# Layer norm statistics of four rows: a hand-written combination in place of four aggregation instructions

## The edit

`bn_stats` leaves six numbers of a row, the count, mean and sum of squared deviations of each of its two halves. The four aggregations (one for each row) and the two operations on their results go. In their place DVE combines the halves of all four rows at once: sum and difference of the two means and the sum of the two squared deviations (three operations), then the negated mean and a quarter of the squared difference (two), then the variance plus epsilon (one), with a drain ahead of each of the three parts. In `d1` and `d2a`, where the negated mean and the variance used to follow a step later, all is now done in the same step, with two more drains in each step; in the other stages it is one more drain. The hidden layer's normalisation adds the negated mean where it subtracted the mean.

```diff
-        mv = sb("mv", [P, 3, 4, K, 2])
+        both = sb("both", [P, 3, 4, K])
...
-                def halves(n):
+                def pairs(n, width):
                     def stage(i, q, slot):
-                        for k in range(K):
-                            dve.bn_aggr(mv[:, n, slot % 4, k, :], stat[:, n, k, :])
+                        rows = stat[:, n, :, :].rearrange("p k f -> p f k")
+                        dve.tensor_tensor(both[:, n, 0, :], rows[:, 1, :], rows[:, 4, :], ALU.add)
+                        dve.tensor_tensor(both[:, n, 1, :], rows[:, 1, :], rows[:, 4, :], ALU.subtract)
+                        dve.scalar_tensor_tensor(out=both[:, n, 2, :], in0=rows[:, 2, :], scalar=width * EPS, in1=rows[:, 5, :],
+                                                 op0=ALU.add, op1=ALU.add)
                     return stage
 
-                def moments(n, done):
+                def means(n):
                     def stage(i, q, slot):
-                        at = slot % 4
-                        dve.tensor_scalar(negmean[:, n, at, :], mv[:, n, at, :, 0:1].rearrange("p k a -> p (k a)"), -1.0, None, ALU.mult)
-                        dve.tensor_scalar(vare[:, n, at, :], mv[:, n, at, :, 1:2].rearrange("p k a -> p (k a)"), EPS, None, ALU.add)\
-                           .then_inc(done.sem, 1)
+                        dve.tensor_scalar(negmean[:, n, slot % 4, :], both[:, n, 0, :], -0.5, None, ALU.mult)
+                        dve.scalar_tensor_tensor(out=both[:, n, 3, :], in0=both[:, n, 1, :], scalar=0.25, in1=both[:, n, 1, :],
+                                                 op0=ALU.mult, op1=ALU.mult)
                     return stage
 
+                def variances(n, width, done):
+                    def stage(i, q, slot):
+                        dve.scalar_tensor_tensor(out=vare[:, n, slot % 4, :], in0=both[:, n, 2, :], scalar=1.0 / width, in1=both[:, n, 3, :],
+                                                 op0=ALU.mult, op1=ALU.add).then_inc(done.sem, 1)
+                    return stage
+
                 return ([SETTLE] + [(rows(n, buf, given), lag) for lag, n, buf, done, *given in items] +
-                        [(moments(n, done), lag + 1) for lag, n, buf, done, *given in items if behind] +
-                        [SETTLE] + [(halves(n), lag) for lag, n, buf, done, *given in items] +
-                        ([] if behind else [SETTLE] + [(moments(n, done), lag) for lag, n, buf, done, *given in items]))
+                        [SETTLE] + [(pairs(n, buf.shape[3]), lag) for lag, n, buf, done, *given in items] +
+                        [SETTLE] + [(means(n), lag) for lag, n, buf, done, *given in items] +
+                        [SETTLE] + [(variances(n, buf.shape[3], done), lag) for lag, n, buf, done, *given in items])
...
-                        last = dve.tensor_scalar(hid[:, at, k, :], hid[:, at, k, :], mv[:, 1, at, k, 0:1],
-                                          rstd[:, 1, at, k:k + 1], ALU.subtract, ALU.mult)
+                        last = dve.tensor_scalar(hid[:, at, k, :], hid[:, at, k, :], negmean[:, 1, at, k:k + 1],
+                                          rstd[:, 1, at, k:k + 1], ALU.add, ALU.mult)
```

More of the change, by code:

```diff
@@ L1062, in edges, with row_stats @@
                 stage_end(dve)
-            def row_stats(*items, behind=1):
+            def row_stats(*items):
                 def rows(n, buf, given):
@@ L1186, in d2b @@
                 pipeline(dve, GROUPS, 8, [(residual, 9), (hidden, 3), (hidden_norm, 5)] +
-                         row_stats((4, 1, hid, s["hst"]), (9, 0, res, s["var"]), behind=0))
+                         row_stats((4, 1, hid, s["hst"]), (9, 0, res, s["var"])))
             def d3(phase, layer):
@@ L1201, in d3 @@
                 pipeline(dve, GROUPS, 8, [(average(s, 0, None, 2), 3), (add_beta, 9)] +
-                         row_stats((5, 0, products_d3, s["var"], s["mm"]), *([(9, 2, aff, s["o2"])] if layer else []), behind=0))
+                         row_stats((5, 0, products_d3, s["var"], s["mm"]), *([(9, 2, aff, s["o2"])] if layer else [])))
             def nodes(n, phase):
```

## What the kernel has to compute

```python
def _layer_norm(x, g, b):
    mu = jnp.mean(x, axis=-1, keepdims=True)
    var = jnp.mean((x - mu) ** 2, axis=-1, keepdims=True)
    return (x - mu) * jax.lax.rsqrt(var + LN_EPS) * g + b
...
x = _layernorm(x + _L0_gnn_ref(...), axis=-1)
x = _layernorm(x + _L1_gnn_ref(...), axis=-1)
x = _layernorm(x + _L2_gnn_ref(...), axis=-1)   # a hidden layer norm over 256 features inside
x = _layernorm(x + _L3_gnn_ref(...), axis=-1)   # two layers, each with a layer norm inside
```

## Baseline

| | |
|---|---|
| median of 3 runs | 4635.93 us (4631.2 to 4648.33) |
| the profiled execution | 4637.41 us, span in the trace 4635.6 us |
| busy over the span | PE 81%, DVE 74%, POOL 64%, ACT 47% |
| `bn_aggr` (L1079) | 2744 instructions, 240.6 us busy, mean 155 ns |
| negated mean (L1085) | 686 instructions, 158.7 us busy, mean 236 ns |
| variance plus epsilon (L1086) | 686 instructions, 115.8 us busy, mean 174 ns |

### Its profile

The page is one execution under the profiler, slowest core; times in us unless marked ns, Lnnn a source line. Parts: engine busy times, 40 slices in busy tenths (PEclk is TensorE's granted clock), DMA queues, the critical chain, the costliest instruction groups (busy, mean ns, idle before and its releaser), DMA issues.

```text
span 4635.6 us, 92934 instructions
## 1 busy us (share of the span) xinstructions
PE 3743.6 (81%) x18956; PEld 2300.1 (50%) x18956; DVE 3452.2 (74%) x13252; ACT 2167.2 (47%) x4510; POOL 2960.5 (64%) x3411
## 2 busy tenths in 40 slices
PE   4775999997789996779997989887688774787776
PEld 1222444884335553337666888886234442334443
DVE  8896653667547877447676888887987888888888
ACT  0001466331457885436553444444155663365666
POOL 4764542676759997743334666666675776766787
PEclk6877999998999998989999999999899997999999
DMA  3334676883468883458884555554367774577775
GB/s 85 95 89 83 181 225 238 274 280 118 140 214 254 263 273 124 152 168 274 268 281 147 170 168 166 169 169 147 111 211 226 235 240 134 164 223 247 228 238 190
DMA packets 578528, 887.82 MB, mean 192 GB/s; under 512 B 133844, under 2 KB 188771, under 8 KB 578107
## 3 DMA queue, kind: packets, MB, share of 16 engines
q1 hardware_dynamic: 361242, 609.56, 41.9%
q10 hardware_dynamic: 162769, 169.41, 10.8%
q0 software_dynamic: 54096, 104.47, 8.6%
HBM read 545.11 MB, written 337.20 MB: 190 GB/s over the span
## 4 chain that ended last, share of the span: by engine, by line
PE 35%; DVE 19%; issue 14%; POOL 14%; DVEq 8%; DMA 5%; SPq 4%; POOLq 1%; ACT 1%; ACTq 0%
PE ps L1496 14%; DVEq L68 7%; POOL got L680 6%; DVE stat L1073 4%; POOL records_by_dst L630 4%; PE ps L1618 3%; PE ps L1619 3%; DVE hit L1021 3%; PE ps L1524 2%; POOL x2T L696 2%; PE ps L1628 2%; DVE hid L1174 2%; POOL rstd L716 2%; PE ps L1556 2%; PE ps L1555 2%
## 5 line engine op out<-in xcount | busy, mean ns | idle before, releaser
L716 POOL TENSOR_TENSOR rstd<-vare,neg_half 128x4 f32<-128x4 f32 x686 | 698.8, 1019 | 620.3 <-DVE vare L1086 617.7
L1496 PE MATMUL ps<-hit,got 128*128 128x512 bf16 x1172 | 466.5, 398 | 334.6 <-DVE hit L1021 208.6
L1292 ACT ACTIVATE xout<-res,shift,rstd 128x128 f32<-128x128 f32 x1176 | 482.6, 486 | 422.8 <-POOL shift L719 408.6
L1114 DVE TENSOR_TENSOR nT<-sums,ps 128x512 f32<-128x512 f32 x490 | 336.1, 686 | 349.0 <-PE ps L1534 274.9
L1267 ACT ACTIVATE evac<-ps 128x512 f32<-128x512 f32 x392 | 234.1, 597 | 677.2 <-PE ps L1496 656.4
L680 POOL DMA_INDIRECT got<-nodes_l,sorted_by_dst x392 | 400.4, 1021 | 158.1 <-issue 106.6
L1496 PE MATMUL ps<-hit,rest 128*128 128x512 bf16 x1172 | 466.3, 398 | 0.0
L1496 PE MATMUL ps<-hit,tail 128*128 128x512 bf16 x1172 | 466.0, 398 | 0.0
L1496 PEld LDWEIGHTS ps<-hit,got 128*128 x1172 | 118.2, 101 | 587.4 <-issue 491.1
L1252 ACT ACTIVATE ps<-zeros 128x512 f32<-128x512 f32 x588 | 344.3, 598 | 29.6 <-SPq L414 7.7
L680 POOL DMA_INDIRECT got_pair<-in_x,sorted_by_dst x196 | 200.4, 1022 | 199.0 <-PE ps L1496 127.0
(11 more groups left out here) (265 smaller groups left out, 9844.8 us busy)
## 6 DMA issues: line engine op xcount, KB each, us to landing
nodes_l<-xout SPq DMA_DIRECT2D x196, 256.0 KB, 3.1
xin<-nodes_l SPq DMA_DIRECT2D x196, 256.0 KB, 2.7
sums<-sums_l SPq DMA_DIRECT2D x196, 256.0 KB
sums_l0a<-evac_pair ACTq DMA_DIRECT2D x98, 256.0 KB
sums_l<-evac_pair ACTq DMA_DIRECT2D x98, 256.0 KB
sums<-sums_l0a SPq DMA_DIRECT2D x98, 256.0 KB
sums_l0b<-evac ACTq DMA_DIRECT2D x98, 256.0 KB
sums<-sums_l0b SPq DMA_DIRECT2D x98, 256.0 KB
```

The costliest lines, as they stand in the source:

```text
L716: pool.tensor_tensor(rstd[:, n, at, :], vare[:, n, at, :], neg_half[:, :], ALU.pow)\
L1114: dve.tensor_tensor(nT[:, slot % 4, :], sums[:, slot, :], ps[:, bank + slot % 2, :], ALU.mult).then_inc(s["nT"].sem, 1)
L1292: last = act.activation(dest[:, slot % ring, k, :], rows[:, slot % rows.shape[1], k, :], ACT.Identity, bias=shift[:, n, at, k:k + 1], scal ...
L1496: last = pe.matmul(into, part.rearrange("p a d -> p (a d)"), w.hit[:, i % w.hits, :], start=False, stop=False, skip_group_check=True)
```

## Timing with the edit

Run time went up by 3.4%.

The changed kernel takes 4793.55 us (median of 8 runs, 4790.77 to 4798.71) against 4635.68 us for the kernel before (8 runs, 4631.2 to 4648.33): 1.0339 times as long, 95% interval 1.0328 to 1.0351, or 157.9 us more. The profiled execution has a span of 4799.4 us.

A forecast was written before the change was run, and what follows sets the result against it. DVE was taken to set the pace in d3b and d3a; +0.17 and +0.16 us a step over 98 steps each gave 16.7 + 15.7 = 32 us, taken as 28: 4664 us, range 4642 to 4690.

The forecast's parts named there:

- Which stages count: In d3b and d3a DVE sets the pace, each piece of work starting without a wait behind the one ahead.
- The price of the longer chain: New chain against old up to nT: 1.30 against 1.13 us in d3b, 0.86 against 0.70 in d3a; 32 us.
- The wait for POOL: In d3b the four operations of the means take about 0.12 us more, as the first negated mean took 0.28.
- A few tenths of a microsecond more are absorbed: In d1 and d2b DVE waits 0.62 and 1.03 us a step, in d2a it is busy 69.14 of 100 us.
- The way to the other side: Collisions with POOL stop, earlier variance frees POOL and ACT in d1: 4610 us; faster by over 0.5% given 0.06.

## Looking back

### Why the prediction was wrong

The direction was forecast, slower; the size was not: 28 us more were forecast, 157.9 were measured.

**Which stages count: right for d3a and d3b.** The prediction said that DVE sets the pace in the last two node stages, and that each added microsecond shows there. They grew by 29.6 and 97.3 us.

**The price of the longer chain: too small, and its sum near only by luck.** The prediction made the new chain 0.16 us a step longer than the old in `d3a` and 0.17 in `d3b`, 32 us in all. With POOL's multiplication in these stages shortened to one row in four, so that almost nothing collides, the change lengthened the step by 0.21 and 0.28 us (median distance of two `nT`), some 48 us over 98 steps each. The stages grew by 7.1 and 30.3 us, 37.4 together, because DVE's pauses in `d3a` went away with the change. In `d3b` the undisturbed chain took 1.30 us up to `nT`, just the forecast total, but that total held 0.12 us of waiting; the two variances up to `nT`, priced at 0.14 us, took 0.25.

**The wait for POOL: the step that failed.** The prediction put the collision in `d3b` at "about 0.12 more, as the first negated mean took 0.28 instead of 0.16", as if it were a property of that instruction and would move with it, and at nothing in `d3a`. It measured about 0.7 us a step in `d3b` and 0.23 in `d3a`. It is what is left of POOL's running multiplication when DVE's first operation that waits for it comes. DVE came 0.29 us into a multiplication of 1.27 us in the kernel before; 0.72 us of it passed under the aggregations and their drain, which do not wait for POOL, and the 0.26 us that were left made the negated mean 0.12 us longer. With the aggregations gone, the first operation of the combination, a sum, meets the multiplication near its beginning, and the whole combination comes behind its end: the sums (two a step, of which the first waits) took 0.52 us on average in `d3b` and up to 1.28, where 0.17 is the plain time.

That is the main cause of the outcome, and the runs show it from two sides. With the multiplication shortened in `d3a` and `d3b` alone, the change costs 76.6 us instead of 157.9, so 81 us hang on that one POOL instruction, and TensorE's lower clock in `d3b` (0.85 of its upper level against 0.96) goes with it (0.95). And with the old aggregations kept, one extra sum of two SBUF operands ahead of them brought the kernel to 4791.86 us, where one extra aggregation in the same place, between the same drains, gave 4697.29.

The Trainium skill, page "SBUF — State Buffer", section "Who interferes with whom", says that a DVE instruction with two SBUF inputs contends with a GpSimd (POOL) instruction that reads SBUF. Its section "Summary: rules for kernel authors" says that the second to issue fully blocks until the first finishes. For POOL's operations of 128x512 elements the traces agree: the sum began 0.32 us behind the multiplication and ended within 0.01 us of its end. For its power of 128x4 they do not: in `d1` of the changed kernel a DVE operation with two SBUF inputs began 0.06 us behind the power's start, with 0.96 us of it to come, and took its plain 0.16 us. There the measurement decides. The section "Who interferes with whom" also names `tensor_scalar` among those that can contend, and here the negated mean, a `tensor_scalar`, waited too, in the kernel before (0.28 us) and in the one with the extra aggregation (0.93 us in `d1`).

**"A few tenths of a microsecond more are absorbed" in the other stages: right for d2a and d2b, wrong for d1.** `d2a` and `d2b` grew by 4.2 and 8.4 us. `d1` grew by 29.8 us. There the sum waits too (it took 0.71 us on average), and DVE's busy time grew by 40.1 us (from 302.2 to 342.3), of which the stage's idle time absorbed 11 (74.8 to 63.7). But the wait alone isn't the price: with the extra sum ahead of the aggregations DVE's busy time in `d1` grew by more (to 349.2) and the stage by 5.0 us, as idle time fell to 32.9. What differs is pauses of DVE once in sixteen steps (below): 23.7 us of them in the changed kernel, 15.6 in the kernel before, none with the extra sum. What sets them was not isolated, so the price of `d1` is accounted for and not explained.

**The way to the other side**, that an earlier variance frees POOL and ACT in `d1`, did not occur: in `d1` POOL was busy for about as long (345.65 and 347.41 us) in a stage that grew longer.

In sum, by stages of the profiled executions: 89.5 us for the collision with POOL's multiplication in `d3a` and `d3b`, 37.4 for the longer chain there less the pauses that went, 29.8 in `d1`, 12.6 in `d2a` and `d2b`, together 169.3, of which the stretches between the stages take 5.5 back. By the median times the collision in `d3a` and `d3b` is 81 of 157.9 us.

### What to carry to other kernels

A DVE instruction's price beside a busy POOL depends on its kind, on POOL's operation and on the moment: here sums and `tensor_scalar` of 128x4 waited for POOL's operations of 128x512, `bn_stats` and `bn_aggr` did not, and no operation waited for the end of POOL's power of 128x4. Before replacing one by several, line up both engines' timelines and ask which of DVE's instructions run beside POOL's and which must wait for its end; an instruction that takes no part in the contention may be the cover under which another engine's long operation passes. Price the first contending instruction by what is left of POOL's operation when it comes, and price the rest as coming behind that.

Operations of 128x4 elements cost 0.07 us each in a row, and 0.24 with a drain; four separate aggregations in a row (0.38 us) with the two operations behind them were cheaper than three dependent levels of batched arithmetic (0.70 us against some 0.90 up to `nT`, undisturbed, in `d3a`).

### What the runs showed of the hardware that was not expected

A wait of DVE for POOL does not appear as idle time or with a releaser: it lies inside the duration of the waiting instruction, and raises DVE's busy time (from 3452.2 to 3642.4 us in the change). Only the mean of one group against its twin of the same shape gives it away (377 against 163 ns).

POOL can be the one that waits. In `d3a` of the kernel after, its multiplication of 128x4 took 0.54 us instead of 0.20, up to the end of a DVE addition of two SBUF operands that had begun before it:

```profile
3751.26 0.69 DVE L1204 TENSOR_TENSOR aff<-aff,b 128x512 f32<-128x512 f32 x1
```

```profile
3751.46 0.54 POOL L719 TENSOR_TENSOR shift<-negmean,rstd 128x4 f32<-128x4 f32 x1 [0.18 <-POOL rstd L716]
```

DVE pauses for some 3 to 5 us once in sixteen steps, which is one turn of the engine's loop. In the changed kernel's `d1` it is in windows of 20 us (DVE busy and count, granted clock, DMA share, GB/s) that these pauses show:

```profile
1480.00:1500.00 20.00, 18.27 (x58) 1.00 0.86 267
1500.00:1520.00 20.00, 11.62 (x43) 0.83 0.59 199
```

The four of this stage lie 70 us apart, and each has a second, shorter one behind it. The first in the timeline of DVE:

```profile
1504.72 0.69 DVE L1122 TENSOR_TENSOR nT<-sums,ps 128x512 f32<-128x512 f32 x1 [4.03 <-issue]
1507.04 0.69 DVE L1150 TENSOR_TENSOR res<-ps,xres 128x512 f32<-128x512 f32 x1 [1.63 <-issue]
```

In `d1` they add up to 23.7 us. The kernel before has four in `d1` too, 3.1 to 4.4 us long and 15.6 us in all, and the profile names PE for three of them:

```profile
1566.69 0.69 DVE L1114 TENSOR_TENSOR nT<-sums,ps 128x512 f32<-128x512 f32 x1 [4.36 <-PE ps L1572]
```

Which stage has them differs from kernel to kernel: the extra aggregation and the extra sum took them out of `d1` and left them in `d3a`, the change left them in `d1` and took them out of `d3a`. So the length and place of the code seem to matter; that is argued, not shown. The Trainium skill, page "Runtime: NRT & Kernel Launch", section "Instruction fetch mechanics", says that a taken branch to a target outside the pages held forces a fetch by DMA and a stall; the spacing of the pauses fits that, and no run here tested it.
